# Graph attention hops: loading head-block states behind the last stores, and a node table laid out by partition

### What is the reference?

```python
agg = entity_emb
out = zeros_like(entity_emb)
for _ in range(3):                                   # a hop
    h, t = agg[head], agg[tail]
    left = h @ q_w
    right = tanh(rel * t @ k_w)                      # rel = edge_emb[edge_type]
    att = sum(left * right, axis=1)
    e = exp(att - segment_max(att, head)[head])
    w = e / segment_sum(e, head)[head]
    summed = segment_sum(w[:, None] * rel * t, head)
    agg = summed / maximum(cnt, 1)[:, None]
    agg = agg / maximum(norm(agg, axis=1), 1e-12)
    out = out + agg + entity_emb
```

### Which lines change?

1. Every head block w has at least one sub-tile behind it, so its last sub-tile is at most number NU - W + w. For the first 21 blocks (SURE_W = W - HS) that lies in a tile before the last one. SyncE now loads the state of such a block in its pipeline's closing steps, once the store of tile (NU - W + w) // 4 is complete: at step t + 10, behind the store of tile t + 1. Of the four others two are loaded by SyncE and two by ScalarE after the last store.
2. SyncE therefore reads 23 of the `sub_last` values into registers at the hop's start (13 before), ScalarE 2 (12 before). VectorE and ScalarE wait on three semaphores of landings in place of two.
3. The node table in DRAM changes from (W, P, D) to (P, W, D), so a partition's blocks lie next to each other. The row of a node becomes (n % 128) * 25 + n // 128; VectorE rewrites the table of tail indices so, once, in the layers before the hops, in five operations.

```diff
@@ graph_layers, SyncE
-            sp.dma_start(d.nodes[0:DW, :, :].rearrange("w p f -> p w f"), x3[:, 0:DW, :]).then_inc(stored, 16)
+            sp.dma_start(d.nodes[:, 0:DW, :], x3[:, 0:DW, :]).then_inc(stored, 16)
...
@@ graph_layers, VectorE, after tails(1)
+            dve.wait_ge(tail_ready, 2)
+            own = k.tail_i[:, 0:NCK]
+            c.link(nc.vector.tensor_scalar(window_i[:, :], own, 7, None, ALU.logical_shift_right))
+            c.add(nc.vector.tensor_scalar(row_f[:, :], own, float(W), None, ALU.mult))
+            c.link(nc.vector.tensor_scalar(step_f[:, :], window_i[:, :], 1.0 - W * P, None, ALU.mult))
+            c.link(nc.vector.tensor_tensor(row_f[:, :], row_f[:, :], step_f[:, :], ALU.add))
+            c.link(nc.vector.tensor_copy(own, row_f[:, :]))
@@ hop_edges
+    SURE_W = W - HS
+    FIRST = (NU - W) // HS
...
@@ hop_edges, SyncE
-            ends = [sp.value_load(k.sub_last[0:1, w:w + 1], min_val=0, max_val=NU - 1) for w in range(HALF_W)]
+            ends = [sp.value_load(k.sub_last[0:1, w:w + 1], min_val=0, max_val=NU - W + w) for w in range(W - 2)]
...
+            def last_state(w, n):
+                sp.dma_start(st[:, w, :], d.state[bass.ds(ends[w], 1), :, :].rearrange("u p f -> p (u f)")).then_inc(st_in[n], 16)
+
             def step(s):
                 if s.exists(NT):
                     load(s)
                 if s.lag(9).exists(NT):
                     store(s.lag(9))
+                if isinstance(s.t, int) and s.t - 10 >= FIRST:
+                    t = s.t - 10
+                    for past in range(t - SB + 1 if t == FIRST else t, t + 1):
+                        sp.wait_ge(state_out[past % SB], 16 * (past // SB + 1))
+                    for w in range(SURE_W):
+                        if (NU - W + w) // HS == t:
+                            last_state(w, 0 if w < HALF_W else 1)
             pipeline(sp, NT, 9, B, step)
-            for b in range(SB):
-                sp.wait_ge(state_out[b], 16 * ((NT + SB - 1 - b) // SB))
-            for w in range(HALF_W):
-                sp.dma_start(st[:, w, :], d.state[bass.ds(ends[w], 1), :, :].rearrange("u p f -> p (u f)")).then_inc(st_in[0], 16)
+            sp.wait_ge(state_out[(NT - 1) % SB], 16 * ((NT - 1) // SB + 1))
+            for w in range(SURE_W, W - 2):
+                last_state(w, 2)
             if again:
                 for n, (w0, w1) in enumerate(((0, HALF_W), (HALF_W, W))):
                     sp.wait_ge(rows_ready, n + 1)
-                    sp.dma_start(table[w0:w1, :, :].rearrange("w p f -> p w f"),
+                    sp.dma_start(table[:, w0:w1, :],
                                  result[:, w0 * P:w1 * P].rearrange("p (w f) -> p w f", f=D)).then_inc(table_out, 16)
@@ hop_edges, ScalarE
-            ends = [act.value_load(k.sub_last[0:1, w:w + 1], min_val=0, max_val=NU - 1) for w in range(HALF_W, W)]
+            ends = [act.value_load(k.sub_last[0:1, w:w + 1], min_val=0, max_val=NU - 1) for w in range(W - 2, W)]
...
-            for w in range(HALF_W, W):
-                act.dma_start(st[:, w, :], d.state[bass.ds(ends[w - HALF_W], 1), :, :].rearrange("u p f -> p (u f)")).then_inc(st_in[1], 16)
-            act.wait_ge(st_in[1], 16 * (W - HALF_W))
+            for w in range(W - 2, W):
+                act.dma_start(st[:, w, :], d.state[bass.ds(ends[w - W + 2], 1), :, :].rearrange("u p f -> p (u f)")).then_inc(st_in[2], 16)
+            act.wait_ge(st_in[1], 16 * (SURE_W - HALF_W))
             for w in range(HALF_W, W):
+                if w == SURE_W:
+                    act.wait_ge(st_in[2], 16 * HS)
                 nc.scalar.activation(spare[:, w - HALF_W, :], st[:, w, 0:D], ACT.Square, accum_out=total[:, w:w + 1]).then_inc(squares_ready, 1)
```

More of the change, by code:

```diff
@@ L1324, in graph_layers @@
         cnt = [m.sb(f"cnt{b}", [P, N]) for b in range(CB)]
+        window_i = m.sb("window_i", [P, NCK], I32)
+        row_f = m.sb("row_f", [P, NCK])
+        step_f = m.sb("step_f", [P, NCK])
         hT = m.sb("hT", [P, NP])
@@ L1433, in _ @@
             sp.wait_ge(norm_dve, 3)
-            sp.dma_start(d.nodes[0:DW, :, :].rearrange("w p f -> p w f"), x3[:, 0:DW, :]).then_inc(stored, 16)
+            sp.dma_start(d.nodes[:, 0:DW, :], x3[:, 0:DW, :]).then_inc(stored, 16)
             sp.wait_ge(norm_act, 3 * AW)
-            sp.dma_start(d.nodes[DW:W, :, :].rearrange("w p f -> p w f"), x3[:, DW:W, :]).then_inc(stored, 16)
+            sp.dma_start(d.nodes[:, DW:W, :], x3[:, DW:W, :]).then_inc(stored, 16)
             sp.wait_ge(stored, 32)
@@ L1722, in hop_edges @@
         left_out = m.sem("left_out")
-        st_in = [m.sem(f"st_in{b}") for b in range(2)]
+        st_in = [m.sem(f"st_in{b}") for b in range(3)]
         squares_ready = m.sem("squares_ready")
@@ L1733, in hop_edges @@
         head_rows = d.head_rows.rearrange("r (s j) p -> r s (j p)", j=J)
-        table_rows = table.rearrange("w p f -> (w p) f")
+        table_rows = table.rearrange("p w f -> (p w) f")
         node_groups = [slice(g * 512, min((g + 1) * 512, NP)) for g in range(G)]
@@ L2030, in _ @@
             nc.vector.tensor_reduce(total[:, 0:HALF_W], sq[:, :].rearrange("p (w f) -> p w f", f=D), AX.X, ALU.add).then_inc(total_ready, 1)
-            dve.wait_ge(st_in[1], 16 * (W - HALF_W))
+            dve.wait_ge(st_in[1], 16 * (SURE_W - HALF_W))
+            dve.wait_ge(st_in[2], 16 * HS)
             c.link(nc.vector.tensor_scalar(part_of[:, :], st[:, :, D], 0.5, None, ALU.max))
@@ L2112, in build @@
             count_pairs(nc, d, k)
-        d.nodes = nc.dram_tensor("nodes", (W, P, D), F32).ap()
+        d.nodes = nc.dram_tensor("nodes", (P, W, D), F32).ap()
         d.left = nc.dram_tensor("left", (32, P, P), F32).ap()
```

### What does the profiler show before the change?

The page is one execution under the profiler, slowest core; times in us unless marked ns, Lnnn a source line. Parts: engine busy times, 40 slices in busy tenths (PEclk is TensorE's granted clock), DMA queues, the critical chain, the costliest instruction groups (busy, mean ns, idle before and its releaser), DMA issues. The chain is left out here.

```text
span 7096.4 us, 136727 instructions
## 1 busy us (share of the span) xinstructions
PE 5054.5 (71%) x29725; PEld 3373.4 (48%) x29725; DVE 4557.9 (64%) x11212; ACT 3201.7 (45%) x9222; POOL 3284.5 (46%) x3737
## 2 busy tenths in 40 slices
PE   8500002777333787888997999996999996999995
PEld 4200001322223233334445777775777775777774
DVE  9600002999899998932006777775777775777776
ACT  0000001555432886820005666664666664666664
POOL 1777774111110000000006777774777775777773
PEclk9655556999656998999998999998999998999998
DMA  0010000111686211255765777776777776777775
GB/s 18 16 26 2 2 2 23 74 73 69 237 280 217 75 64 52 73 203 212 275 235 153 191 186 185 184 182 142 191 186 184 185 185 142 193 185 185 184 185 122
DMA packets 942752, 989.65 MB, mean 139 GB/s; under 512 B 134280, under 2 KB 817797, under 8 KB 926496
## 3 DMA queue, kind: packets, MB, share of 16 engines
q1 hardware_dynamic: 809780, 699.34, 33.9%
q0 software_dynamic: 127664, 286.49, 15.9%
q10 hardware_dynamic: 5184, 2.38, 0.1%
HBM read 680.67 MB, written 414.38 MB: 154 GB/s over the span
## 5 line engine op out<-in xcount | busy, mean ns | idle before, releaser
L1796 POOL DMA_INDIRECT hop_tail_rows<-nodes,hop_tail_at x2496 | 2366.0, 948 | 2402.0 <-DVE hop_tail_at L1944 1653.8
L1902 ACT ACTIVATE hop_ex<-hop_ps_logit,hop_neg_max 128x128 f32<-128x128 f32 x2496 | 882.5, 366 | 792.2 <-DVE hop_neg_max L1972 746.9
L2002 DVE SCALAR_TENSOR_TENSOR hop_state<-hop_state,hop_scale,hop_ps_sum 128x128 f32<-128x128 f32 x2496 | 860.8, 345 | 67.4 <-PE hop_ps_sum L1845 1.1
L1845 PEld LDWEIGHTS hop_ps_sum<-hop_rt,hop_exT 128*128 128x128 f32 x4992 | 654.1, 192 | 313.6 <-issue 156.5
L930 POOL DMA_INDIRECT slots<-edges_rec,edges_pos_i x689 | 665.9, 966 | 212.5 <-issue 209.5
L1859 PE MATMUL hop_ps_logit<-hop_right,hop_left 128*128 128x128 f32 x4992 | 722.8, 288 | 0.0
L1838 PE MATMUL hop_ps_right<-hop_rtT,graph_kw 128*128 128x512 f32 x1248 | 694.3, 638 | 0.9 <-ACT hop_rtT L1889 0.6
L1983 DVE TENSOR_TENSOR hop_rt<-hop_tail_rows,hop_ps_rel 128x512 f32<-128x512 f32 x624 | 428.8, 687 | 401.3 <-DMA hop_tail_rows<-nodes,hop_tail_at 371.3
L1246 PE MATMUL asum_ps<-asum_e_all,asum_lhs 128*99 128x416 f32 (+3 forms) x1600 | 574.5, 502 | 153.9 <-DVE asum_e_all L1209 153.9
L1859 PEld LDWEIGHTS hop_ps_logit<-hop_right,hop_left 128*128 128x128 f32 x4992 | 603.9, 191 | 141.4 <-issue 141.4
L1845 PE MATMUL hop_ps_sum<-hop_rt,hop_exT 128*128 128x128 f32 x4992 | 662.4, 276 | 6.2 <-ACT hop_exT L1894 6.1
(11 more groups left out here) (448 smaller groups left out, 9244.7 us busy)
## 6 DMA issues: line engine op xcount, KB each, us to landing
state<-hop_state SPq DMA_DIRECT2D x624, 258.0 KB
hop_left<-left SPq DMA_DIRECT2D x2496, 64.0 KB
cum<-count_cum POOLq DMA_DIRECT2D x368, 391.0 KB
layers_cnt<-cnt SPq DMA_DIRECT2D x75, 1562.5 KB, 6.7
hop_kinds<-type_rows SPq DMA_DIRECT2D x207, 384.0 KB
cntT<-split_cntT POOLq DMA_DIRECT2D x25, 1600.0 KB, 9.1
hop_tail_rows<-nodes,hop_tail_at POOLq DMA_INDIRECT x2496
split_cum<-cum SPq DMA_DIRECT2D x25, 1564.0 KB
```

What stands on the lines that cost most here:

```text
L1796: pool.indirect_dma_start(tail_rows[b][:, j, :], None, table_rows, bass.IndirectOffsetOnAxis(ap=tail_at[b][:, j:j + 1], axis=0)).then_inc( ...
L1845: mm = nc.tensor.matmul(ps_sum[s.slot(SUMS)][:, u * D:(u + 1) * D], exT[s.slot(2)][:, j * P:(j + 1) * P], rt[s.slot(6)][:, j, :], start=(j ...
L1902: act_ex = nc.scalar.activation(ex[s.slot(2)][:, at], ps_logit[s.slot(2)][:, at], ACT.Exp, bias=neg_max[s.slot(2)][:, u:u + 1], accum_out= ...
L2002: nc.vector.scalar_tensor_tensor(state[b][:, u, 0:D], was, scale[n][:, u:u + 1], ps_sum[s.slot(SUMS)][:, u * D:(u + 1) * D], ALU.mult, ALU ...
```

### How long did it take before?

| | |
|---|---|
| time, median of 3 | 7096.26 us |
| profiled execution: time, span | 7099.22 us, 7096.4 us |
| granted TensorE clock, mean | 0.878 |
| PE, DVE, ACT, POOL busy | 71%, 64%, 45%, 46% |
| gathers of tail rows (L1796) | 2496, 948 ns each |
| loads of states at the hop ends (L1779, L1930) | 39 and 36 |

### Did it help?

The kernel needs nearly the same time, 0.24% less.

The changed kernel takes 7080.63 us (median of 12 runs, 7077.72 to 7086.7), the kernel before 7096.55 us (12 runs, 7092.9 to 7105.08): 15.9 us less, ratio 0.9976 with a 95% interval of 0.9968 to 0.9985. The profiled execution took 7086.7 us (span 7084.0, granted clock 0.881), the slowest of the twelve, so its 12.4 us under the span before are less than the medians show.

The account below looks back on a forecast made before the run. The prediction took a serial tail to bound the kernel at a hop's end; 17 us less there and 3 more for index reads gave 14 gained: 7082 us, range 7073 to 7091.

Parts of the forecast that it names:

- the gain in the tail: At each hop's end, 21 of 25 state loads leave earlier, so the root comes 5 to 6.5 us sooner, 15 to 19 for three.
- the table's stores: Stores of the node table in its new layout: they move the same bytes, so they were given no gain.
- the price of the index reads: At each hop's start, ten more SyncE reads cost 6.8 us, mostly hidden: 0 to 2 us per hop remain, 3 in all.
- the last store: At the first hop's end, the last four sure loads follow this store at roughly 4828.4 to 4830.4, late ones from 4830.8.
- ScalarE's twelve squares: At the first hop's end, all twelve done by 4836.6 after late states land at about 4833.8; 0.30 us each.
- the lead: GpSimd starts by itself, needing the first product only for gather 25, at 4894.25; this hides most of the reads' delay.
- the whole gap of 8.8 us: From left's last store to the first kinds load on SyncE, taken as 0.68 us per index read.
- VectorE's rewriting of the tail indices: Claimed to lie under TensorE's count matmuls; no cost was entered in the sum.
- The step that I left out: A gain from the node table's stores, which the forecast put at nothing because the bytes stay the same.

### Why was the prediction right, and where its steps were not?

I forecast 7082 us, 7073 to 7091; it is 7080.6. Of the three steps behind it the gain in the tail had the right mechanism and was sized too large, the table's stores were put at nothing and are worth some 5 us, and the price of the index reads held. That the sum came within 2 us is luck in part: the two misses cancel.

**The main cause of the gain is the shortened wait between the last state and the root** (ScalarE's square root of the norms at a hop's end). In the traces it went from 16.1, 15.9 and 16.0 us in the three hops to 10.9, 10.3 and 11.5, 15.3 us in sum. With the early loads alone, the node table laid out as before, the kernel took 7086.1 us against 7096.6, 10.6 less (ratio 0.9986, 0.9977 to 0.9995). In that kernel's trace this wait is 12.8 us shorter in sum, and one gather waits 2.3 us above the usual for the index reads: 10.5 net.

**The tail: 15 to 19 us forecast, 17 in my sum; 12 to 15 in the traces.** The three traces of kernels with the early loads show 15.3, 12.8 and 11.9 us, 13.3 in the mean or 4.4 per hop, where I had 5 to 6.5. The step that failed is the last store: I let it leave as soon as the last state was done. SyncE's program has a wait for an older store and four early loads ahead of it, so it leaves 1.9 to 4.7 us later, 2.9 in the mean of nine hop ends, and everything behind it moves along: from that store to the root it is 8.4 to 9.0 us in all nine. When the early loads were added to the kernel before and their data left unread, last state to root grew from 16.0 to 18.9 us and the kernel took 7106.0 us, against 7099.4 with ten more index reads alone: that is the price, 2.2 us per hop by the times (6.6 over 3). It is paid out of a larger gain. Only eight loads are left to issue behind the last store in place of 25, VectorE has squared its 13 states early, and in the first hop of the changed kernel ScalarE's twelve squares start 7.3 us after the last state (4837.98 against 4830.68), where I had said 5.4 and the kernel before took 12.0.

**The table's stores: this step missed.** I said that they move the same bytes and gave them nothing. The layout alone, on the kernel before, took 7092.4 us, 4.3 less; the ratio's interval, 0.9986 to 1.0004, doesn't exclude nothing, but the trace places the difference. Root to the next hop went from 17.56 to 15.75 us and from 11.10 to 9.25, and the table's store to the first hop's start from 7.11 to 5.28: 1.8 us in each of three places, 5.5 in sum. The stores' median landing went from 5.4 to 3.9 us with the same megabytes in 8832 fewer packets (9600 of 512 bytes became 768). Bytes were the wrong measure. Whether it is the number of the packets that costs or their small size, no run separates.

The Trainium skill, "DMA: Bandwidth & Descriptors", section Specifications, puts the least transfer for line rate at 512 bytes, and by that rule rows of 512 bytes would already be at full rate and the layout change nothing. The measurement differs, 5.4 against 3.9 us to land, and decides.

**The index reads: forecast 0 to 2 us per hop, 3 in all; held.** Ten more reads on the kernel before gave 7099.4 us, 2.7 more (1.0003, 0.9994 to 1.0012); reading the indices between the first tiles' loads on the changed kernel gave 7078.5, 2.2 less. Neither is clear of noise by itself, but the traces agree with both: GpSimd's 25th gather waited 2.7 us above its usual 0.30 in the one, and in the changed kernel 2.6 in sum of the three hops, a pause that is gone in the other. The reason also held: GpSimd's gathers pace the hop and start without these reads, and need a product of tail rows only from gather 25 on. With thirty more reads that gather waited 13.87, 10.84 and 10.50 us in the three hops, 34.3 above the usual, and the kernel took 7130.5 us, 34.1 more. The delay is free up to the lead and passed on whole beyond it.

Two of its numbers were off. I had read the lead in hop 2, where the first product ended 7.2 us before gather 25 (4887.04 and 4894.25). In hop 1 it is only 4.0 us (3783.58 and 3787.53): no early gather there takes 3.09 us as the second one of hop 2 does, and SyncE's first load for the tiles (the kinds load) comes 1.2 us later after the hop's first transfer. So in hop 1 of the changed kernel gather 25 did idle, 1.9 us. And I had divided the whole gap of 8.8 us ahead of the first kinds load by 13 reads. The gap is 14.4 us with 23 reads and 25.4 with 43, so a further read costs 0.56 us and ten cost 5.6, not 6.8.

The same page of the Trainium skill, section Latency and other measured facts, gives `tensor_load` a floor of about 600 ns; if these reads are such loads, 0.56 us for each further one lies close to it and a little below.

**The sum agreed better than its terms.** I had 17 less in the tail and 3 more in the reads. The runs say about 13 less in the tail, 5 less at the stores and 2.6 more in the reads: about 16, where 15.9 was measured. The step that I left out made up for what the late last store took. VectorE's rewriting of the tail indices, which I gave nothing, shows no price in the traces. The stretches from the last gather to the last state were 8 us longer in the profiled execution of the change; that arose ahead of the early loads, where the last product of tail rows started 1.3 and 4.3 us later in two of the hops, and I take it as scatter of one execution: with the same early loads unread the stretches were 30.6, 30.6 and 29.3 us, where the kernel before had 28.9, 31.6 and 31.0.

### What carries over to other kernels?

A serial tail of stores, a wait and loads can be hidden behind the pipeline's last steps for every item whose completion is certain ahead of time, but the queue that issues them must not stand in front of the store that the rest waits for: here that store left 2.9 us late per hop, and 4.4 us per hop were gained in spite of it. A delay ahead of an engine that feeds the pacing engine is free up to the pacing engine's lead, and the trace shows both sides of that comparison before anything is built; read the lead at every place where it counts, as it was 4.0 us in one hop and 7.2 in another. When a store's bytes stay the same, count its packets too.

### What did the runs show of the hardware?

Writing 1.6 MB from 128 partitions as rows of 512 bytes or as one run of 4.5 to 8 KB per partition differs: a median of 5.4 us against 3.9 to land for one of the two stores that make it up, and 1.8 us on the path for the pair. Reading one word from on-chip memory into a SyncE register has no row of its own: it shows only as a gap between two of the queue's transfers. That gap was 0.04 us with no read, 8.8 with 13, 14.4 with 23 and 25.4 with 43: about 1.5 us once and 0.56 for each read. A store of 258 KB was known complete 3.25 us after its issue with nothing issued behind it and 4.0 us with four loads of 64.5 KB behind it. PE idled for 2.93 us until 4813.11 us in the changed kernel, and its granted clock from 4812 to 4816 us was 0.50 (the level of 1.2 GHz); in the kernel before it idled 0.20 us there and had 1.00.
